# First image of a deformable convolution: evacuations dealt out anew, offsets ahead of the first sample, waits by bank

### What does this kernel compute?

```python
x = x + _L0_conv_ref(_gn(x), ...)         # deformable 3x3 convolution, 8 images of 16x16x64
t = _to_tokens(x)
t = t + _L1_attn_ref(_ln_t(t), ...)       # attention
t = t + _L1_ffn_ref(_ln_t(t), ...)        # 16 experts, top 2

def _dcnv4(x, ...):                       # inside _L0_conv_ref
    om = (depthwise_conv3x3(x) @ om_w + om_b).reshape(n, h, w, G, KK * 3)
    offset, mask = ...                    # y and x offsets and a weight for each of 9 taps, 8 groups
    sampled = ((1-ty)*(1-tx))*v00 + ((1-ty)*tx)*v01 + (ty*(1-tx))*v10 + (ty*tx)*v11
    return einsum(sampled, mask) @ op_w   # bilinear samples, weighted and summed over the taps
```

### What does the change do?

Of the first image's 14 evacuations, that of (X, 3) goes from VectorE to ScalarE, and the last two change places. VectorE turns only the first two chunks of `b` into hats (by min and subtract, with a negative sign that the mask of that chunk undoes); ScalarE turns chunks 2 and 3. The first `sample` waits for the evacuation of the two banks of its first half, and before its second half for the next two; the last pair of banks is waited for in the second `sample`. The first offset matmuls of the next image stand ahead of the first `sample` instead of behind it. The spread of a chunk of `a` signals two semaphores, one for each half of its four DMAs; a product waits for its own half.

```diff
-        a_filled = [sem(f"a_filled{k}") for k in range(PAIRS)]
+        a_filled = [[sem(f"a_filled{k}_{h}") for h in range(2)] for k in range(PAIRS)]
-        FIRST = [(kind, k) for k in range(PAIRS) for kind in (Y, M, X) if (kind, k) != (X, PAIRS - 1)]
-        BY_ACT = [job for job in FIRST if job[0] == Y]
-        BY_DVE = [job for job in FIRST if job[0] != Y]
+        FIRST = [(Y, 0), (M, 0), (X, 0), (Y, 1), (M, 1), (X, 1), (Y, 2),
+                 (M, 2), (X, 2), (Y, 3), (M, 3), (X, 3), (M, 4), (Y, 4)]
+        BY_ACT = [job for job in FIRST if job[0] == Y or job == (X, 3)]
+        BY_DVE = [job for job in FIRST if job not in BY_ACT]
+        TURNED = 2
+        FIRST_B = PAIRS - TURNED
 # SyncE, fill
-                          .then_inc(a_filled[k], 16)
+                          .then_inc(a_filled[k][m // 2], 16)
 # TensorE
+            def emptied(t):
+
+                for r in (7 + 2 * t, 8 + 2 * t):
+                    if FIRST[r] in BY_ACT:
+                        pe.wait_ge(rep_out, BY_ACT.index(FIRST[r]) + 1)
+                    else:
+                        pe.wait_ge(first_out, BY_DVE.index(FIRST[r]) + 1)
 # TensorE, sample
                 if isinstance(i, int) and i == 0:
-                    if v == 0:
-                        pe.wait_ge(rep_out, len(BY_ACT))
-                        pe.wait_ge(first_out, len(BY_DVE))
-                    if v in (0, 2, 4, 6):
+                    if v < 2:
+                        emptied(2 * v)
+                    if v in (0, 2):
                         pe.wait_ge(first_hat, v // 2 + 1)
-                    if v == 8:
-                        pe.wait_ge(b_done, 1)
+                    if v in (4, 6, 8):
+                        pe.wait_ge(b_done, (2, 3, 1)[v // 2 - 2])
                 elif v in (0, 2, 4, 6, 8):
-                    pe.wait_ge(b_done, PAIRS * i + (1, 3, 4, 5, 2)[v // 2] - (PAIRS - 1))
+                    pe.wait_ge(b_done, PAIRS * i + (1, 3, 4, 5, 2)[v // 2] - (PAIRS - FIRST_B))
...
                 for m in range(DUOS):
                     r = slice(32 * m, 32 * m + 32)
+                    if isinstance(i, int) and i == 0 and v == 0 and m == 2:
+                        emptied(1)
 # TensorE, image
                 for v in range(BATCHES):
+                    if first_image and v == 0:
+                        job(0, i, par, slab, made)
                     sample(v, i, par)
-                    job(2 * v, i, par, slab, made)
+                    if not first_image or v:
+                        job(2 * v, i, par, slab, made)
 # ScalarE, copy_rep
                 if kind == Y and positive(n):
-                    act.wait_ge(a_filled[k], 16 * DUOS * n)
+                    for half in a_filled[k]:
+                        act.wait_ge(half, 16 * 2 * n)
 # ScalarE, first_reps
-                for k in range(PAIRS):
-                    bank = first_bank(FIRST.index((Y, k)))
-                    act.wait_ge(rep_ps, FIRST.index((Y, k)) + 1)
+                for kind, k in BY_ACT:
+                    bank = first_bank(FIRST.index((kind, k)))
+                    act.wait_ge(rep_ps, FIRST.index((kind, k)) + 1)
                     if k < PAIRS - 1:
-                        act.activation(a[:, pair_taps(k), :].rearrange("p t x -> p (t x)"), bank, ACT.Abs)\
+                        dst = a if kind == Y else b[0]
+                        act.activation(dst[:, pair_taps(k), :].rearrange("p t x -> p (t x)"), bank, ACT.Abs)\
                            .then_inc(rep_out, 1)
...
-                    act.wait_ge(rep_out, k + 1)
-                    v = a[:, pair_taps(k), :]
-                    act.activation(v, v, ACT.Relu, bias=1.0, scale=-1.0).then_inc(a_hat, 1)
+                    if kind == Y:
+                        act.wait_ge(rep_out, BY_ACT.index((kind, k)) + 1)
+                        v = a[:, pair_taps(k), :]
+                        act.activation(v, v, ACT.Relu, bias=1.0, scale=-1.0).then_inc(a_hat, 1)
                 v = b[0][:, TAPS - 1, :]
                 act.activation(v, v, ACT.Relu, bias=1.0, scale=-1.0).then_inc(b_done, 1)
+                act.wait_ge(first_out, BY_DVE.index((X, 2)) + 1)
+                for k in range(TURNED, PAIRS - 1):
+                    v = b[0][:, pair_taps(k), :]
+                    act.activation(v, v, ACT.Relu, bias=1.0, scale=-1.0).then_inc(b_done, 1)
 # VectorE, weight
-                if w % 4 == 0:
-                    dve.wait_ge(a_filled[v // 2], 16 * DUOS * (i + 1))
+                if w % 4 < 2:
+                    dve.wait_ge(a_filled[v // 2][h], 16 * 2 * (i + 1))
 # VectorE, first_out_mask
-                sign = -1.0 if k < PAIRS - 1 else 1.0
+                sign = -1.0 if k < TURNED else 1.0
 # VectorE, the loop over the chunks
                 first_out_mask(k)
-                if k < PAIRS - 1:
+                if (X, k) in BY_DVE:
                     first_abs(k)
+                if k < TURNED:
                     first_turn(k)
```

### What does the profiler show before the change?

One profiled execution on the slowest core, in us unless ns is written; L12 is line 12 of the kernel. 1 busy time (PEld: TensorE's weight loads), 2 busy tenths in 40 slices (PEclk: granted clock), 3 DMA queues, 4 the chain that ended last, 5 costly groups with the idle time before them and its releaser, 6 DMA issues. The chain is left out here.

```text
span 463.5 us, 9728 instructions
## 1 busy us (share of the span) xinstructions
PE 411.4 (89%) x3276; PEld 232.7 (50%) x3276; DVE 337.9 (73%) x733; ACT 258.5 (56%) x568; POOL 141.0 (30%) x172
## 2 busy tenths in 40 slices
PE   0649999999999999999998447989999999999995
PEld 0523344343543434434331235867676777777663
DVE  3475987879878798787889545769687776868652
ACT  2633663656636566465630055476767677676752
POOL 2342323224232342223300145123232423323322
PEclk9976999999999999999999755699999999999998
DMA  8078792966829578294780150000000000000000
GB/s 253 4 164 226 165 227 66 222 159 161 227 61 226 147 165 235 54 230 131 179 232 1 45 228 0 2 0 2 2 0 13 1 1 13 1 2 1 11 3 11
DMA packets 28409, 44.91 MB, mean 97 GB/s; under 512 B 6864, under 2 KB 11088, under 8 KB 27984
## 3 DMA queue, kind: packets, MB, share of 16 engines
q1 hardware_dynamic: 28368, 44.39, 37.7%
HBM read 6.11 MB, written 0.52 MB: 14 GB/s over the span
## 5 line engine op out<-in xcount | busy, mean ns | idle before, releaser
L641 DVE TENSOR_TENSOR prod<-ps_t,a_rep 128x1024 f32<-128x1024 f32 x128 | 151.9, 1218 | 38.8 <-PE ps_t L351 37.9
L351 PE MATMUL ps_t<-b,vt 32*128 32x512 f32 x512 | 74.9, 655 | 7.5 <-DVE mask L678 5.6
L746 POOL TENSOR_TENSOR a<-a,mask 128x512 f32<-128x512 f32 (+1 forms) x40 | 46.8, 1169 | 85.0 <-ACT a L507 80.9
L371 PE MATMUL ps_d<-prod,keep 128*32 128x512 f32 x512 | 68.9, 610 | 0.3
L1200 POOL TENSOR_TENSOR total<-total,share 128x256 f32<-128x256 f32 x56 | 40.8, 729 | 87.4 <-DVE share L1094 87.0
L301 PEld LDWEIGHTS ps_m<-om_r,sel 128*128 128x128 f32 x192 | 28.9, 188 | 75.3 <-ACT mask L486 28.2
L1078 DVE TENSOR_TENSOR hidden<-ps_h,gated 128x256 f32<-128x256 f32 x128 | 51.4, 415 | 4.1 <-ACT gated L1293 2.4
L1293 ACT ACTIVATE gated<-ps_h 128x256 f32<-128x256 f32 x128 | 47.9, 388 | 7.5 <-PE ps_h L1413 1.1
L301 PE MATMUL ps_m<-om_r,sel 128*128 128x256 f32 x192 | 49.2, 334 | 0.0
L1094 DVE TENSOR_TENSOR share<-ps_yf,factor 128x256 f32<-128x256 f32 x56 | 23.7, 423 | 30.7 <-ACT factor L1287 13.1
L1413 PE MATMUL ps_h<-xf,w_h 128*128 128x256 f32 x128 | 43.7, 342 | 2.0 <-ACT gated L1293 2.0
(11 more groups left out here) (150 smaller groups left out, 674.5 us busy)
## 6 DMA issues: line engine op xcount, KB each, us to landing
a_rep<-a SPq DMA_DIRECT2D x128, 256.0 KB, 4.7
a_rep<-a SPq DMA_DIRECT2D x32, 128.0 KB
w_f<-in_w SPq DMA_DIRECT2D x2, 1024.0 KB, 5.8
start<-in_start SPq DMA_DIRECT2D x1, 1344.0 KB, 7.9
x_turned<-in_x_turned SPq DMA_DIRECT2D x1, 512.0 KB, 3.7
t_tok<-in_x SPq DMA_DIRECT2D x1, 512.0 KB, 9.7
w<-in_w SPq DMA_DIRECT2D x1, 512.0 KB, 7.6
select_f<-in_select SPq DMA_DIRECT2D x1, 512.0 KB, 8.4
```

The lines of the kernel that those rows point to most:

```text
L351: mm = pe.matmul(out, vt[par][r, v % 2, :, :, :].rearrange("p j y c -> p (j y c)"), b[par][r, pair_taps(v // 2), :].rearrange("p t x -> p ...
L371: mm = pe.matmul(ps_d[r, :], fold[:, v % 2, :], p, start=v == 0, stop=False, skip_group_check=True)
L641: dve.tensor_tensor(p[:, :, :], t[:, :, :], a_rep[par][:, ms, pair_taps(v // 2), :].rearrange("p m t x -> p m (t x)"), ALU.mult).then_inc( ...
L746: pool.tensor_tensor(v, v, mask[(PAIRS * par + k) % 2][:, 0:wide, :], ALU.mult).then_inc(a_done, 1)
```

### How long did it take before?

| | |
|---|---|
| time, median of 3 | 465.24 us (464.5 to 465.62) |
| profiled execution | 465.35 us, span 463.5 us |
| TensorE busy | 411.4 us (89% of the span) |
| VectorE busy | 337.9 us (73%) |
| ScalarE busy | 258.5 us (56%) |
| GpSimd busy | 141.0 us (30%) |
| granted TensorE clock, 40 slices | 9976999999999999999999755699999999999998 |

### What happened to the run time?

Run time went down by 1.3%.

The changed kernel takes 458.80 us (median of four, 457.82 to 459.27) against 464.87 us beside it: a ratio of 0.9867, 95% interval 0.9842 to 0.9891, 6.1 us faster. The profiled execution took 459.05 us with a span of 457.2.

The account below looks back on a forecast made before the run. The prediction took the first image's prologue, with TensorE idle behind VectorE's evacuations and then at low clock, as the bound; 8 of 9.2 us counted, 465.2 less 8 gives 457.2 us, range 455.0 to 461.5.

Parts of the forecast that it names:

- The first offsets: First image's prologue: waiting for ScalarE's bank alone, they run near 27.4 us, inside TensorE's idle time.
- The first sample: First image's prologue: needing only the third mask and third absolute value, done near 28.1, it starts 3.5 us earlier.
- ScalarE's next copy: First image's prologue: ScalarE's three added operations, about 1.8 us, lie before this copy, now near 29.2 us.
- each batch costs what it did: Behind the first image's fifth product, the cost of each batch stays unchanged.
- The rival forecast: First two images: the DMA queue, 0.90 busy, paces them, nothing gained, ScalarE's 1.8 us on the chain: 467.0; slower 0.03.
- full-clock sum: First image: second offsets near 30.1, second sample 31.2, fifth product 34.7 us in place of 43.96, 9.2 us off.
- low-clock branch of the forecast: First image: should the clock fall nonetheless, the same order ends at 38.4 us and saves 5.5.
- the spread by its rate: DMA limits little: at 205 to 247 GB/s a 1 MB chunk lands every 4.6 us, a batch pair takes 5.9.
- the 1.2 us that it held back: First image: 8 of the 9.2 us counted on, since short gaps may touch the clock or a chunk come late.

### Why was the prediction right, with a gain two microseconds too large?

**The main cause** is the order, shown from both sides: moving the next image's first offset matmuls into the time in which TensorE would wait takes them, and the copy that must follow them, off the chain between the first and the second sample. Made alone in the kernel before (with the two last evacuations swapped) the time falls from 464.77 to 462.38 us; undone alone in the changed kernel it rises from 458.8 to 461.3. That is 2.4 to 2.5 of the 6.1 us (1.9 where each kernel is set against the kernel before that was timed with it).

**The rest** follows step by step. With the order in place, the waits by bank and the halved signals together bring 462.38 down to 460.40, 2.0 us: the first sample starts at 28.25 in place of 31.92. Taking the evacuation and the two turns off VectorE brings 460.40 down to 458.8, another 1.6. The three steps make 6.0 of the 6.1 us. The parts lean on one another: in the finished kernel, going back to one signal for a whole chunk costs 1.2 us by itself (460.0); its share of the 2.0 was not taken apart. Each price holds what the clock did in that run: it was low from 28.9 to 42.6 us in the kernel before, from 30.4 to 40.6 with the order alone, from 29.4 to 36.2 in the changed kernel.

**The path was as forecast.** The first offsets were to run inside TensorE's idle gap, near 27.4: 27.65. The first sample was to start 3.5 us earlier than 32.03: 28.68, so 3.35. ScalarE's next copy, behind its three added operations, was put near 29.2: 29.28. Behind the fifth product of the first image, the point up to which the forecast added its steps, each batch costs what it did: 6.43 us ahead there, 6.26 at the end of the convolution. The rival forecast, that the DMA queue paces the first two images so that nothing is gained, is refuted by that.

**The step that failed is the size of the full-clock sum:** with TensorE's clock held at 1.00 the forecast put the fifth product at 34.7 us in place of 43.96, 9.2 us sooner, and counted on 8. The clock fell after all, at 29.4 us, with 0.50 until about 36.2. The low-clock branch of the forecast (5.5 us saved, fifth product at 38.4) was the nearer one: 37.53, 6.43 us saved, because the clock also came back sooner than that sum allowed for, before the third sample (1.14 us in place of 2.07). The range, up to 461.5 us, had left room for a fallen clock.

**And the 9.2 us would not have come at full clock either.** With the gaps of the changed kernel filled by idle matmuls the clock stayed at 1.00, and the fifth product came at 36.03, not 34.7: 7.9 us saved. The second product waits for the second half of the first chunk, which landed at 32.2 to 32.7 us in the changed kernel and in three variants of it, whatever their clock. The prediction priced the spread by its rate (a chunk every 4.6 us), said that it limits little, and left a late chunk to the 1.2 us that it held back; for the first chunk it is a limit. The run with the gaps filled also shows what the clock is worth in the changed kernel: 1.7 us (457.07 against 458.8).

**How much the clock weighs in the kernel before** is half open. With its gap filled by twelve idle matmuls the clock held, and the fifth product came 4.1 us sooner without any wait shortened; but a pause of TensorE some 85 us later, with a low clock behind it, gave 3.2 us back in the profiled run, and the time, 465.1 against 465.3, shows no gain.

### What carries over to other kernels?

Work of the next stage that waits for one buffer only belongs ahead of a wait for many: here it ran wholly inside that wait, and what must follow it on another engine was done in time. Where a sum leans on a full clock, work it out at both levels and let both count in the forecast: a gap of 5.6 us cut to 1.1 did not hold the clock in the changed kernel. A stream of copies is no limit by its rate and may still be one by the landing of its first piece: look for that wait before counting on an earlier consumer.

### What did the runs show of the hardware?

- The clock fell in the changed kernel while TensorE was working: busy 1.31 of 2.40 us from 26.5 to 28.9 with the clock at 1.00, busy throughout from 28.7, and 0.50 from 29.4. It stayed at 0.50 through 6.8 us of unbroken work. With some more matmuls ahead (TensorE busy 5.71 of 5.80 us from 20.7 to 26.5 in place of 4.90, and 1.96 of 2.40 us behind it) it did not fall. With one signal for a whole chunk it did not fall there either, at 5.31 and 1.23 us busy in the same stretches, but at 33.7 us, behind a wait of 2.32 us; so these runs do not tell what decides on the fall.
- Twelve added matmuls in the first image were followed by a pause of 1.84 us in TensorE's stream near 124 us, with nothing waited for, and by a spread of 4.5 us between executions of that kernel (461.96 to 466.41) where the changed one spreads over 1.5. The link between the two is argued, not shown.
- In the changed kernel a copy of 256 KB from SyncE's queue took 3.8 us at least and 4.7 in the median from issue to landing (the copies issued up to 40 us). By the fit in the Trainium skill ("DMA: Bandwidth & Descriptors", Anatomy of one DMA), 2 us fixed and 436 GB/s, which is for copies issued by GpSimd, one such copy would take about 2.6 us, an estimate. Here the next copies are issued before the first has landed (0.95 us for an issue, in the median), and the measured landing decides.
